# Other opening orders, tail steps spaced further apart, and ten blocks multiplied in unsplit fp32

## The diff under test

Each sweep after the first opens with a list of its own. In the lists a word is a row and a column by their places in the sweep's order, and an `n` marks a block that TensorE takes in fp32 straight from `raw`, one fp32 multiply for each tile, with no `mat_hi` and `mat_lo`: two blocks in CONV_1, eight in CONV_2. Such a block keeps its `raw` slot until TensorE has used it. The operands of the two convolutions are first written in fp32 (`u_full`, in the place of `row_sums`) and split from there; the subtraction is one instruction in place of four. Most tail steps get later places, by the row's number within its sweep. HYPER's result is stored from `sum_n` and no longer by way of `x_res`.

```diff
+OPENING = {
+    MLP_U: "00 10 23 33 01 32 11 44 22 45 55 54",
+    MLP_LAST: "00 01 10 23 11 33 32 45 54 55",
+    CONV_1: "00 10 23 01 11 33 44 22 45n 32n 55",
+    CONV_2: "00 10n 01 22 43 50 11 23n 20 21n 44 45 41 30n 42 66n 40n 51 54 53 32 67n 52 55 33 31 76 77n",
+    HYPER: "",
+}
+HELD = 2
+NATIVE = set()
 
 
...
+    shares = sweep + 1 < SWEEPS and KINDS[sweep + 1] != HYPER
     if KINDS[sweep] == HYPER:
-        cols = order_of(sweep - 1)
-        return [v for i in outs for j in cols for v in single(sweep, i, j)]
+        inputs = order_of(sweep - 1)
+        NATIVE.update((sweep, i, inputs[k]) for i in outs for k in HYPER_NATIVE)
+        return [v for i in outs for j in inputs for v in single(sweep, i, j)]
     seq = []
-
-    def alone(*pairs):
-        for i, j in pairs:
-            seq.extend(single(sweep, i, j))
-
-    a, b, c, d, e, f = outs[:6]
-    if sweep and KINDS[sweep - 1] in (MLP_LAST, CONV_1):
-        alone((a, a), (b, a), (c, c), (c, d), (a, b), (b, b), (d, c), (d, d), (e, e), (e, f))
-    elif sweep:
-        alone((a, a), (b, a), (a, b), (b, b), (c, c), (c, d), (d, c), (d, d))
+    for word in OPENING[KINDS[sweep]].split() if sweep else ():
+        i, j = outs[int(word[0])], outs[int(word[1])]
+        if "n" in word:
+            NATIVE.add((sweep, i, j))
+        if "+" in word:
+            seq += double(sweep, i, j)
+        else:
+            seq += single(sweep + 1 if "*" in word else sweep, i, j)
     for k, i in enumerate(outs):
         first = k // 2 * 2
         own = outs[first:] if sweep == 0 else outs[first:first + 2]
-        alone(*((i, j) for j in own if (sweep, i, j, 0) not in seq))
-        seq.extend(shared_visits(sweep, i, outs[:first], 2 if k == BLOCKS - 1 else 1 if k else 0))
+        for j in own:
+            if (sweep, i, j, 0) not in seq:
+                seq += single(sweep, i, j)
+        held = outs[first - HELD:first] if k == BLOCKS - 1 else outs[first - 1:first] if k else []
+        later = []
+        for j in outs[:first]:
+            now, then = (sweep, i, j, 0) not in seq, shares and (sweep + 1, i, j, 0) not in seq
+            if now and then and j not in held:
+                seq += double(sweep, i, j)
+            else:
+                seq += single(sweep, i, j) if now else []
+                later += single(sweep + 1, i, j) if then else []
+        seq += later
     return seq
 
 
...
+SPLITS = [g for g in range(GRANULES) if LOADS[g // HALVES] not in NATIVE]
+SPLIT_RANK = {g: n for n, g in enumerate(SPLITS)}
+
+
...
 TENSOR_PLACES = {
-    MLP_U: {"dense2": 2, "dense3": 4, "natural": 6},
-    MLP_LAST: {"dense2": 2, "natural": 4},
-    CONV_1: {"natural": 3},
+    MLP_U: {"dense2": (3, 4, 4, 4, 4, 4, 4, 1), "dense3": (6, 7, 7, 7, 7, 7, 7, 2), "natural": (11, 11, 11, 11, 11, 11, 11, 5)},
+    MLP_LAST: {"dense2": (3, 3, 3, 3, 3, 3, 3, 2), "natural": (5, 5, 5, 6, 6, 6, 6, 2)},
+    CONV_1: {"natural": (2, 2, 2, 3, 2, 1, 2, 2)},
+    CONV_2: {"natural": (4, 6, 4, 4, 4, 4, 4, 4)},
+    HYPER: {"natural": (1, 0, 0, 0, 0, 0, 0, 4)},
 }
-TENSOR_PLACES |= {CONV_2: TENSOR_PLACES[CONV_1], HYPER: TENSOR_PLACES[CONV_1]}
 SCALAR_PLACES = {
-    MLP_U: {"leaky1": 0, "leaky2": 3, "leaky3": 5, "operand": 7},
-    MLP_LAST: {"leaky1": 0, "leaky2": 3, "root": 7, "operand": 9},
-    CONV_1: {"evacuate": 0, "root": 6, "operand": 8},
+    MLP_U: {"leaky1": 0, "leaky2": (4, 5, 5, 5, 5, 5, 5, 2), "leaky3": (7, 8, 8, 8, 8, 8, 8, 3), "operand": (12, 12, 12, 12, 12, 12, 12, 6)},
+    MLP_LAST: {"leaky1": 0, "leaky2": (4, 4, 4, 4, 4, 4, 4, 3), "root": (9, 9, 9, 9, 9, 9, 9, 4), "operand": (14, 14, 14, 14, 14, 14, 14, 7)},
+    CONV_1: {"evacuate": 0, "root": (4, 4, 4, 4, 4, 4, 4, 3), "operand": (5, 6, 5, 5, 5, 5, 5, 5)},
+    CONV_2: {"evacuate": 0, "root": (16, 9, 9, 9, 9, 9, 9, 9), "operand": (16, 21, 18, 16, 16, 16, 16, 12)},
+    HYPER: {"evacuate": 0, "root": 14},
 }
-SCALAR_PLACES |= {CONV_2: SCALAR_PLACES[CONV_1], HYPER: {"evacuate": 0, "root": 6}}
 VECTOR_PLACES = {
-    MLP_U: {"evacuate": 0, "operand": 7},
-    MLP_LAST: {"evacuate": 0, "bias": 5, "leaky3": 5, "sum": 5, "moments": 6, "norm": 7, "normalise": 8,
-               "operand": 9, "next_bias": 12},
-    CONV_1: {"evacuate": 0, "sum": 3, "moments": 4, "norm": 6, "normalise": 7, "operand": 8},
+    MLP_U: {"evacuate": 0, "operand": (11, 11, 11, 11, 11, 11, 11, 5)},
+    MLP_LAST: {"evacuate": 0, "bias": (6, 6, 6, 7, 7, 7, 7, 3), "leaky3": (6, 6, 6, 7, 7, 7, 7, 3), "sum": (6, 6, 6, 7, 7, 7, 7, 3), "moments": (7, 7, 7, 7, 7, 7, 7, 3), "norm": (9, 9, 9, 9, 9, 9, 9, 4), "normalise": (9, 9, 9, 9, 9, 9, 9, 5), "operand": (14, 14, 14, 14, 14, 14, 14, 7), "next_bias": 16},
+    CONV_1: {"evacuate": 0, "sum": (2, 2, 2, 3, 2, 1, 2, 2), "moments": (3, 2, 2, 3, 2, 2, 2, 2), "norm": (4, 4, 4, 4, 4, 4, 4, 3), "normalise": (4, 5, 4, 5, 5, 5, 5, 3), "operand": (5, 6, 5, 5, 5, 5, 5, 5)},
+    CONV_2: {"evacuate": 0, "sum": (4, 6, 4, 4, 4, 4, 4, 4), "moments": (6, 9, 6, 6, 5, 6, 6, 6), "norm": (16, 9, 9, 9, 9, 9, 9, 9), "normalise": (16, 11, 11, 11, 11, 11, 11, 11), "operand": (16, 21, 18, 16, 16, 16, 16, 12)},
+    HYPER: {"evacuate": 0, "sum": (1, 0, 0, 0, 0, 0, 0, 4), "moments": 9, "norm": 14, "normalise": 19},
 }
...
+        u_full = row_sums
...
-                    wait_low(sp, gone - 1)
+                    if gone - 1 in SPLIT_RANK:
+                        wait_low(sp, gone - 1)
+                    else:
+                        sp.wait_ge(use_done, max(FREED[gone - 2:gone]) + 1)
    
...
                     for c in range(tail.i * TILES, (tail.i + 1) * TILES):
-                        done = nc.scalar.activation(target[:, tile(c)], x_res[:, tile(c)], ACT.Copy,
+                        done = nc.scalar.activation(u_full[:, tile(c)], x_res[:, tile(c)], ACT.Copy,
                                                     scale=scale[:, c:c + 1])
-                    done.then_inc(u_hi_ready, 1)
+                    done.then_inc(u_full_ready, 1)
+                    act.wait_ge(u_full_ready, n - FIRST_NORMED + 1)
+                    nc.scalar.activation(target[:, cols(tail.i)], u_full[:, cols(tail.i)],
+                                         ACT.Copy).then_inc(u_hi_ready, 1)
 
...
-                    if kind in (MLP_U, CONV_2):
-                        source = natural[:] if kind == MLP_U else x_res[:, cols(i)]
-                        nc.vector.tensor_tensor(low[:, cols(i)], source, high[:, cols(i)].bitcast(f32),
-                                                ALU.subtract).then_inc(u_ready, 1)
-                        return
-                    scale = {MLP_LAST: conv1_scale, CONV_1: conv2_scale}[kind]
-                    for c in range(i * TILES, (i + 1) * TILES):
-                        done = nc.vector.scalar_tensor_tensor(low[:, tile(c)], x_res[:, tile(c)], scale[:, c:c + 1],
-                                                              high[:, tile(c)].bitcast(f32), ALU.mult, ALU.subtract)
-                    done.then_inc(u_ready, 1)
+                    source = {MLP_U: natural[:], CONV_2: x_res[:, cols(i)]}.get(kind, u_full[:, cols(i)])
+                    nc.vector.tensor_tensor(low[:, cols(i)], source, high[:, cols(i)].bitcast(f32),
+                                            ALU.subtract).then_inc(u_ready, 1)
...
+                native = use.granule not in SPLIT_RANK
                 if use.sweep == 0:
                     pe.wait_ge(x_split, order_of(0).index(use.j) + 1)
+                elif not native:
+                    pe.wait_ge(u_ready, TAIL[use.sweep - 1, use.j].n + 1)
                 else:
-                    pe.wait_ge(u_ready, TAIL[use.sweep - 1, use.j].n + 1)
-                if FIRST_USE[use.granule] == t:
+                    whole = normed if KINDS[use.sweep] == HYPER else u_full_ready
+                    pe.wait_ge(whole, TAIL[use.sweep - 1, use.j].n - FIRST_NORMED + 1)
+                if native:
+                    load = use.granule // HALVES
+                    pe.wait_ge(raw_loaded[load % RAW_SLOTS], 16 * (load // RAW_SLOTS + 1))
+                    if load in DIAGONALS:
+                        pe.wait_ge(diagonal_added, DIAGONALS.index(load) + 1)
+                elif FIRST_USE[use.granule] == t:
                     wait_low(pe, use.granule)
                 if own:
                     target = acc[TAIL[use.sweep, use.i].n % ACC_BANKS]
                 else:
                     target = part[PART[use.sweep, use.i].n % PART_BANKS]
                 high, low = u_hi[use.sweep % 2], u_lo[use.sweep % 2]
+                full = x_res if KINDS[use.sweep] == HYPER else u_full
                 for k in range(GRANULE_TILES):
                     jt = use.j * TILES + (use.granule % HALVES) * GRANULE_TILES + k
                     start, stop = use.first and k == 0, use.last and k == GRANULE_TILES - 1
                     strip = slice(k * BLOCK, (k + 1) * BLOCK)
+                    if native:
```

(75 more changed lines are left out.)

## The program it belongs to

```python
for _ in range(3):                                   # L0, keeps v
    v = mlp(adj @ u, uv_W1..3, uv_b1..3)             # three dense layers, leaky_relu after each
    u = mlp(adj @ v, vu_W1..3, vu_b1..3)             # the last u is not needed
x = layernorm(x + v)
A = adj + eye; d = A.sum(axis=1)
x = layernorm(x + (d**-.5)[:, None] * A * (d**-.5)[None, :] @ x @ L1_W.T + L1_b)
x = layernorm(x + relu((A * d**-.5 * d**-.5) @ (x @ L2_W) + L2_b))
x = layernorm(x + (adj.T @ x) / adj.sum(axis=0)[:, None])
```

## Baseline

| what | before |
|---|---|
| median of 3 runs | 1637.94 us (1636.83 to 1638.52) |
| the profiled execution, its span | 1637.84 us, 1636.1 us |
| TensorE busy | 1562.0 us (95%) |
| VectorE busy | 1224.3 us (75%) |
| ScalarE busy | 936.8 us (57%) |
| GpSimd busy | 512.0 us (31%) |
| DMA | 394.21 MB, mean 241 GB/s |
| the chain that ended last | TensorE 72%, VectorE 18%, DMA 4%, ScalarE 3% |

### Its profile

The page is one execution under the profiler, slowest core; times in us unless marked ns, Lnnn a source line. Parts: engine busy times, 40 slices in busy tenths (PEclk is TensorE's granted clock), DMA queues, the critical chain, the costliest instruction groups (busy, mean ns, idle before and its releaser), DMA issues.

```text
span 1636.1 us, 19457 instructions
## 1 busy us (share of the span) xinstructions
PE 1562.0 (95%) x6896; PEld 1253.6 (77%) x6896; DVE 1224.3 (75%) x1613; ACT 936.8 (57%) x1427; POOL 512.0 (31%) x286
## 2 busy tenths in 40 slices
PE   7999999999998999989999899998999988999997
PEld 6788788788886888868888678886888766777775
DVE  6888865868557566576763876669876699999997
ACT  5765655656555565565554555445554555677664
POOL 2155855656555657356571000002000100000000
PEclk9999999999999999999999999999999999999999
DMA  9987655755555565565654556656566677899995
GB/s 344 345 280 257 232 206 200 288 206 206 208 207 208 201 220 196 210 224 180 232 203 158 206 182 221 215 206 235 204 230 210 233 277 262 324 345 364 352 364 199
DMA packets 56173, 394.21 MB, mean 241 GB/s; under 512 B 6416, under 2 KB 7056, under 8 KB 8720
## 3 DMA queue, kind: packets, MB, share of 16 engines
q1 hardware_dynamic: 54432, 390.09, 66.8%
q0 software_dynamic: 640, 2.10, 0.3%
q10 hardware_dynamic: 1008, 0.79, 0.1%
HBM read 390.86 MB, written 2.10 MB: 240 GB/s over the span
## 4 chain that ended last, share of the span: by engine, by line
PE 72%; DVE 18%; DMA 4%; ACT 3%; issue 2%; POOL 1%; ACTq 0%; DVEq 0%
PE acc L738 14%; PE acc L739 14%; PE acc L740 14%; DVE mat_lo L498 11%; PE part L738 8%; PE part L740 8%; PE part L739 8%; DMA raw<-stream 4%; PE tail L649 4%; PE tail L659 2%; ACT mat_hi L397 2%; DVE x_res L573 1%; DVE sum_n L540 1%; DVE stats L551 1%; POOL raw L368 1%
## 5 line engine op out<-in xcount | busy, mean ns | idle before, releaser
L498 DVE TENSOR_TENSOR mat_lo<-raw,mat_hi 128x1024 fp32r<-128x1024 f32 x736 | 1010.0, 1399 | 367.4 <-ACT mat_hi L397 262.9
L397 ACT ACTIVATE mat_hi<-raw 128x1024 fp32r<-128x1024 f32 x608 | 625.9, 1055 | 324.1 <-PE part L740 216.6
L738 PE MATMUL acc<-mat_hi,u_hi 128*128 128x512 f32 x1472 | 614.3, 417 | 33.2 <-DVE mat_lo L498 30.1
L374 POOL TENSOR_TENSOR row_sums<-row_sums,raw 128x512 f32<-128x512 f32 x256 | 472.2, 1845 | 386.9 <-DMA raw<-stream 367.0
L740 PE MATMUL acc<-mat_hi,u_lo 128*128 128x512 f32 x1472 | 577.3, 392 | 0.0
L739 PE MATMUL acc<-mat_lo,u_hi 128*128 128x512 f32 x1472 | 577.3, 392 | 0.0
L738 PEld LDWEIGHTS acc<-mat_hi,u_hi 128*128 128x128 f32 x1472 | 279.1, 190 | 124.5 <-issue 68.8
L739 PEld LDWEIGHTS acc<-mat_lo,u_hi 128*128 128x128 f32 x1472 | 279.1, 190 | 67.7 <-issue 15.7
L740 PEld LDWEIGHTS acc<-mat_hi,u_lo 128*128 128x128 f32 x1472 | 278.5, 189 | 59.7
L738 PE MATMUL part<-mat_hi,u_hi 128*128 128x512 f32 x576 | 227.6, 395 | 7.0 <-DVE u_lo L587 7.0
L739 PE MATMUL part<-mat_lo,u_hi 128*128 128x512 f32 x576 | 225.5, 391 | 0.0
(11 more groups left out here) (67 smaller groups left out, 533.4 us busy)
## 6 DMA issues: line engine op xcount, KB each, us to landing
raw<-stream SPq DMA_DIRECT2D x368, 1024.0 KB, 5.0
x_res<-stream SPq DMA_DIRECT2D x8, 256.0 KB, 9.3
x_res<-stream SPq DMA_DIRECT2D x2, 1024.0 KB, 8.3
out_blocks<-x_res POOLq DMA_DIRECT2D x8, 256.0 KB, 3.9
w<-weights ACTq DMA_DIRECT2D x1, 448.0 KB, 6.4
b_rows<-row_biases ACTq DMA_DIRECT2D x3, 64.0 KB, 6.6
w<-weights ACTq DMA_DIRECT2D x1, 64.0 KB, 5.3
ident<-constants ACTq DMA_DIRECT2D x1, 64.0 KB, 6.3
```

The lines of the kernel that those rows point to most:

```text
L374: nc.gpsimd.tensor_tensor(row_sums[:, here], row_sums[:, here], raw_of(g)[:, t * BLOCK:(t + 1) * BLOCK], ALU.add).then_inc(row_added, 1)
L397: nc.scalar.activation(mat_hi[:, split_slot(g), :], raw_of(g), ACT.Copy).then_inc(hi_done, 1)
L498: nc.vector.tensor_tensor(mat_lo[:, split_slot(g), :], raw_of(g), mat_hi[:, split_slot(g), :].bitcast(f32), ALU.subtract).then_inc(lo_done, 1)
L738: nc.tensor.matmul(target[:], high[:, tile(jt)], hi, start=start, stop=False)
```

## Expected

TensorE was taken to bound most of the span, VectorE the part around CONV_2, and loads HYPER. The terms -7 -10 -6 +2 -5 summed to about -26 us, so 1612 us, range 1594 to 1630 us.

## Measured

The kernel now needs 1.7% less time.

The changed kernel takes 1611.46 us (median of 4 runs, 1611.22 to 1613.08); the kernel before took 1638.23 us beside it. The ratio is 0.9833, with a 95% interval of 0.982 to 0.9847.

The account below looks back on a forecast made before the run.

Parts of the forecast that it names:

- VectorE binds around CONV_2: From 1300 to 1380 us VectorE, busy 77 of 80 us, sets the end; elsewhere mostly TensorE does.
- minus 7 for CONV_2: CONV_2: net gain from its unsplit blocks, 15 us back less 8 us paid for fp32.
- 17 us lost: 1300 to 1380 us: TensorE has about 63 us of work in 80 us; 15 of the 17 expected back.
- where 10 were forecast: TensorE's fp32 price for the forty tiles of the ten unsplit blocks: plus 10 us, 8 of them in CONV_2.
- CONV_1's two unsplit blocks, plus 2 forecast: CONV_1: its two unsplit blocks cost 2 us.
- The other term booked for CONV_1: Other gaps, CONV_1's opening above all, may give 5 us.
- the 3 forecast: CONV_1: plus 2 us for its unsplit blocks against minus 5 for other gaps, its opening above all.
- Later places end the standing on the dense layers, minus 10: Later places end TensorE's 12.7 us dense-layer standing, with more blocks before the first needing the last column: minus 10 us.
- MLP_LAST, minus 6: 900 to 1000 us, MLP_LAST's opening and first tails: TensorE loses 11 us; steps further apart give half back, minus 6.
- HYPER gains nothing since its loads bind it: HYPER: no gain, as its DMA share is 0.96 at 358 GB/s and its loads are the same.
- The strongest other side: Held raw slots delay loads and shorter cover in convolution openings stalls TensorE: 10 us slower, 1648 us; chance of slower 0.10.
- The sum: Whole kernel: -7 -10 -6 +2 -5, about -26 us, giving 1612 us.

## Looking back

### Why the prediction was right

It gave 1612 us, and 1611.5 came. The main cause of the 26.5 us is that TensorE stands less for the engines that prepare its data: the waits listed for it add up to 43.6 us, where they were 64.5. About half the gain comes from the ten unsplit blocks: with them split again the kernel took 1624.4 us, and TensorE's wait for VectorE's subtraction was 34.7 us in place of 19.7. The other half is the orders and places together: in that kernel with split blocks TensorE waited 4.7 us for the activations of the dense layers on ScalarE and 2.1 for operands from VectorE, where the kernel before had 15.2 and 9.5. Point by point:

- **VectorE binds around CONV_2: right.** With the ten blocks split again CONV_2 took 147.9 us, not 136.4. With them split, but only an eighth of VectorE's subtraction left in them, the kernel took 1614.1 us and CONV_2 135.4. So it is VectorE's time.
- **Its size: too small, minus 7 for CONV_2 and 12.0 measured (9 to 12 by other traces of the same stage).** The forecast was that of 17 us lost 15 come back, and 8 are paid for fp32. A subtraction there takes 1.2 us, not the mean of 1.4, so VectorE is relieved of 16 times 1.2, 19 us and not 22. The price was a little less than forecast: fp32 multiplies start every 0.43 us, two for a tile are 0.86 against 0.68 for three at 0.227, so plus 7 us for forty tiles where 10 were forecast, and 6 for the 32 in CONV_2. The unsplit blocks alone made CONV_2 11.5 us shorter. If the price lay wholly on the path, which no run shows, some 17 us came back: all that was lost, and not 15. Part of the lost 17 us was clock, granted at 0.91 in one of the two windows; in both it is 1.00 now.
- **CONV_1's two unsplit blocks, plus 2 forecast: wrong in sign.** They gave 6.4 us (195.8 us without, 189.4 with). This was the step that failed: fp32 was priced by TensorE's own time, as if TensorE had been busy there. It had been standing for VectorE, which had the tails of two rows to do, and its clock was down (0.59 over 8 us). With these blocks split and an eighth of their subtraction left CONV_1 took 193.1 us, so VectorE's subtraction is some 3 of the 6.4; the trace suggests that the rest is the work that TensorE can do meanwhile. The other term booked for CONV_1, 5 us won in gaps in its opening above all, had the wrong sign too: its new order and places without unsplit blocks cost 3.9. The order alone cost 6.7 (198.6 us), and the places, which in CONV_1 move nearer to the row, gave 2.8 back. That the stage still gained 2.5 us, near the 3 forecast, is luck.
- **Later places end the standing on the dense layers, minus 10: the direction right, the account incomplete.** That wait fell from 12.7 to 2.6 us, and the first four sweeps became 6.0 us shorter. But places and orders were summed as if each helped alone. The new orders under the old places took 1654.8 us, slower than before. The new places under the old orders, run in the second to fourth sweep, took 619 us there, where the kernel before takes 605 and the whole change 600. A later operand needs an opening long enough to reach its first use. Together, without unsplit blocks, they gave 1624.4 us, ratio 0.9908.
- **The second sweep lost 2.4 us, which was not forecast.** Its opening is twelve single-use blocks, and while GpSimd sums rows VectorE's subtractions run slower than TensorE uses them: nine in a row took 15.0 us, 1.66 each, and TensorE uses a granule in six multiplies at 0.227, 1.36 us. It waited 3.5 us for them in that sweep, and not at all before. Without those sums, which leaves the degrees wrong, that wait is gone and the new order wins 4.6 us in that sweep.
- **MLP_LAST, minus 6: 4.6 measured.**
- **HYPER gains nothing since its loads bind it: right in time (1.4 us), and only partly in cause.** Freeing VectorE of eight blocks there made it 6.7 us longer, so VectorE's time alone does not bind it. But its loads waited for slots that VectorE's subtractions free, and not for their own rate alone: with a fifth raw slot CONV_2 and HYPER took 319.6 us instead of 328.2, at the same bytes, and TensorE's multiplies made 86% of HYPER's chain of waits.
- **The strongest other side had two parts.** That the new openings of the convolutions leave TensorE standing was real: with the new orders alone CONV_1 and CONV_2 took 6.7 and 3.1 us longer than before. The places and the unsplit blocks make up for it. That unsplit blocks hold their raw slots was real too: with eight of them put into HYPER a load behind one waited 7.0 us for its slot, one behind a split block 2.7. That this cost the change anything is not shown. HYPER took 188.8 us with orders and places alone and 191.8 in the change, but 192.6 with all blocks split and an eighth of the subtraction left in the ten, where no block is held longer. So HYPER gives part of CONV_2's gain back either way: the two stages together took 336.7, 328.2 and 328.1 us.

The sum hit because errors cancelled: 5 us too little for CONV_2, 4 too much for the MLP sweeps. How the lost 2.4 us of the second sweep could be kept is open: with its old order and places back the total was 1612.2 us, not to be told from the change.

### What to carry to other kernels

An order of work and the places of the steps that follow from it are one choice: the new orders alone made this kernel 0.9% slower, the new places under the old orders made three sweeps 14 us longer, and the two together made the kernel 0.9% faster. Work that is dearer on the main engine (fp32 at 0.86 us a tile for 0.68) can be free, or better, where that engine stands waiting for the one that prepares its data; price it by the wait that it fills. It holds its input buffer longer, so a slot more may be due with it: five raw slots in place of four, won by letting tail buffers share, brought 1600.4 us.

### What the runs showed of the hardware

- VectorE's subtraction of two 128 x 1024 operands in SBUF takes 1.2 us, and up to 2.35 us while GpSimd adds rows in SBUF: with the new places under the old orders seven of them took 13.5 us. In the trace of the kernel before, the 477 subtractions that no GpSimd instruction overlaps take 1.22 us on average and 1.23 at most, the 259 that one overlaps 1.73 on average. Without GpSimd's additions the mean of all is 1.23 us where it was 1.40, and the whole kernel 9 us (before) or 11 us (after) shorter. The Trainium skill, "SBUF — State Buffer", in its section on the two separate sides, says that a VectorE instruction with two SBUF inputs and a GpSimd instruction that reads SBUF exclude each other; the traces agree with it.
- An fp32 multiply of 128 x 512 is two records that start 0.43 us apart, an fp32r one a single record that starts 0.23 us after the one before. The Trainium skill, "FP8 and Floating Point Precision", under TensorE precision notes, gives fp32 four passes; 0.86 against 0.227 us is 3.8 times, which is near it.
- After TensorE stood for 2.6, 4.2 and 4.6 us (in three kernels) it went on at 1.2 GHz (granted 0.54 over the 3.2 us that followed the first), fp32r multiplies 0.43 us apart instead of 0.23, and then at 2.4 GHz again. Unsplit blocks that kept it at work through the same place kept the clock at 1.00.
